# Two tiles' GpSimd transfers moved between the splits of the attention, the first product with V one chunk later, projections one tile earlier

## The edit

Three things. GpSimd does the transfers of slot 2 behind the third split of the sequence and those of slot 3 behind the fifth, where before all of slots 0 to 3 came ahead of the first split (in the first sequence slots 2 and 3 are empty). PE does the product with V of chunk 0 in the round of chunk 4, behind the scores of chunk 4, and those of chunks 1 and 2 in the round of chunk 5; from round 6 on the order is as before. PLAN moves the last tile step of each of the first three sequences into slot 0 of the next one, so the q and k projections are issued one tile earlier. All engines but GpSimd keep the place of slots 2 and 3 in their order.

```diff
-PLAN = ((0, 0, 0, 0, 3, 2, 2, 1, 1, 1, 1, 1),
-        (1, 1, 1, 1, 1, 1, 1, 1, 1, 1, 1, 1),
-        (1, 1, 1, 1, 1, 1, 1, 1, 1, 1, 0, 1),
-        (1, 2, 2, 1, 0, 0, 0, 0, 0, 0, 0, 0))
+PLAN = ((0, 0, 0, 0, 3, 2, 2, 1, 1, 1, 1, 0),
+        (2, 1, 1, 1, 1, 1, 1, 1, 1, 1, 1, 0),
+        (2, 1, 1, 1, 1, 1, 1, 1, 1, 1, 0, 0),
+        (2, 2, 2, 1, 0, 0, 0, 0, 0, 0, 0, 0))
...
             def attend(b, beside):
-                for n in range(4):
+                for n in range(2):
                     beside(n)
                 for c in range(NCH):
                     split(b, c)
+                    if c == 2:
+                        beside(2)
+                    if c == 4:
+                        beside(3)
                 if b:
                     add_y(b)
...
-                    if c >= 3:
-                        n = c - 3
+                    for n in {4: (0,), 5: (1, 2)}.get(c, (c - 3,) if c >= 6 else ()):
                         if n == NCH - 1:
```

## What the kernel has to compute

```python
xn = layernorm(x)
# branch 1: windowed attention (16 heads of 8, window 32) gated against a linear recurrence, then an MLP
n1   = layernorm(xn, ln1_g, ln1_b)
attn = softmax(mask(q @ k.T / sqrt(8))) @ v @ W_O + b_O    # q, k, v = n1 @ W_qkv; each block of 32 sees itself and the one before
s[t] = A * s[t-1] + (n1 @ B_w + u)[t];  y = s @ C_w        # u, g from n1 @ W_ug + b_ug
x2   = xn + sigmoid(g) * attn + (1 - sigmoid(g)) * y
br1  = x2 + gelu(layernorm(x2, ln2_g, ln2_b) @ mlp_W1 + mlp_b1) @ mlp_W2 + mlp_b2
# branch 2: mixture of 8 experts, 2 for each token, each 128 -> 512 -> 128
sel, w = top2(softmax-weighted router(ln(xn)))
br2  = ln(sum_k w_k * expert[sel_k](ln(xn)))  * out_ln_w + out_ln_b
out  = xn + br1 + br2
```

## Baseline

| what | value |
|---|---|
| time, median of 3 runs | 278.6 us (278.25 to 279.1) |
| profiled execution, its own time | 277.38 us |
| its span | 275.6 us |
| PE busy | 201.6 us, 73% |
| DVE busy | 187.0 us, 68% |
| POOL busy | 157.8 us, 57% |
| ACT busy | 142.2 us, 52% |
| mean granted TensorE clock | 0.921 |
| POOL gathers (L497) | 39, 41.3 us, 1060 ns each |
| POOL scatters (L504) | 39, 43.7 us, 1121 ns each |
| POOL splits (L465) | 32, 40.5 us, 1275 ns each |
| chain that ended last | DVE 38%, PE 36%, POOL 11%, issue 7% |

### Its profile

The page is one execution under the profiler, slowest core; times in us unless marked ns, Lnnn a source line. Parts: engine busy times, 40 slices in busy tenths (PEclk is TensorE's granted clock), DMA queues, the critical chain, the costliest instruction groups (busy, mean ns, idle before and its releaser), DMA issues.

```text
span 275.6 us, 5998 instructions
## 1 busy us (share of the span) xinstructions
PE 201.6 (73%) x2151; PEld 150.9 (55%) x2151; DVE 187.0 (68%) x500; ACT 142.2 (52%) x349; POOL 157.8 (57%) x147
## 2 busy tenths in 40 slices
PE   0045502785999998678999997879999958686840
PEld 0032301243999886337699684366997934346440
DVE  3995899997275159796622379976235299788954
ACT  1059550128576888234647794255477832421481
POOL 1530063886277778876656777875542437884330
PEclk9999975797599999997999999979999999889795
DMA  6637002930168987400656976005565007300005
GB/s 201 203 98 208 0 0 92 337 149 5 30 189 267 387 282 191 156 2 10 194 161 188 299 213 207 4 12 174 148 206 195 19 31 222 86 2 1 0 9 143
DMA packets 23023, 36.65 MB, mean 133 GB/s; under 512 B 2833, under 2 KB 16402, under 8 KB 22994
## 3 DMA queue, kind: packets, MB, share of 16 engines
q1 hardware_dynamic: 20498, 31.15, 36.3%
q0 software_dynamic: 2496, 5.12, 6.6%
HBM read 30.56 MB, written 5.70 MB: 132 GB/s over the span
## 4 chain that ended last, share of the span: by engine, by line
DVE 38%; PE 36%; POOL 11%; issue 7%; ACT 3%; DMA 2%; SPq 1%; POOLq 0%; ACTq 0%; DVEq 0%
PE S L897 10%; PE EO L908 10%; DVE smax L1111 4%; DVE sc L1116 4%; POOL expert_rows L504 4%; POOL xg L497 4%; DVE S L1109 3%; DVE pS L1122 3%; PE OV L880 3%; DVE pT L1036 2%; POOL pT L465 2%; DMA x<-in_x 2%; PE XT L889 1%; PE GA L873 1%; PE GB L873 1%
## 5 line engine op out<-in xcount | busy, mean ns | idle before, releaser
L504 POOL DMA_INDIRECT expert_rows<-eo,oid x39 | 43.7, 1121 | 34.5 <-DVE eo L1187 28.4
L497 POOL DMA_INDIRECT xg<-token_rows,gid x39 | 41.3, 1060 | 22.0 <-PE XT L889 10.0
L663 ACT ACTIVATE heT<-S,pk 128x128 f32<-128x128 f32 x156 | 44.6, 375 | 10.8 <-PE S L897 10.3
L465 POOL TENSOR_TENSOR pT<-pS,const 128x512 f32<-128x512 f32 x32 | 40.5, 1275 | 10.0 <-DVE pS L1122 9.9
L1187 DVE TENSOR_TENSOR eo<-EO,pk 128x128 f32<-128x128 f32 x39 | 11.3, 291 | 50.8 <-PE EO L908 45.9
L897 PE MATMUL S<-xeT,pk 128*128 128x128 f32 x312 | 44.7, 290 | 0.0
L807 PE MATMUL S<-kx,qT 128*32 128x256 f32 x512 | 34.8, 397 | 12.0 <-DVE sc L1116 6.8
L908 PE MATMUL EO<-pk,heT 128*128 128x128 f32 x312 | 43.0, 282 | 0.7 <-DVE eo L1187 0.7
L897 PEld LDWEIGHTS S<-xeT,pk 128*128 128x128 f32 x312 | 41.2, 206 | 1.6 <-issue 1.4
L630 ACT ACTIVATE pr<-sc 128x256 f32<-128x256 f32 x32 | 13.4, 418 | 54.1 <-DVE sc L1116 54.1
L908 PEld LDWEIGHTS EO<-pk,heT 128*128 128x128 f32 x312 | 39.6, 199 | 1.1 <-ACT heT L663 0.6
(11 more groups left out here) (185 smaller groups left out, 352.3 us busy)
## 6 DMA issues: line engine op xcount, KB each, us to landing
pk<-in_pk SPq DMA_DIRECT2D x39, 579.0 KB, 5.3
token_rows<-xhat SPq DMA_DIRECT2D x8, 256.0 KB, 3.6
pk<-expert_rows SPq DMA_DIRECT2D x8, 256.0 KB, 4.8
x<-in_x SPq DMA_DIRECT2D x4, 256.0 KB, 3.8
xg<-token_rows,gid POOLq DMA_INDIRECT x39, 4.9
expert_rows<-eo,oid POOLq DMA_INDIRECT x39, 4.6
m<-in_m SPq DMA_DIRECT2D x2, 256.0 KB, 3.5
out<-comb SPq DMA_DIRECT2D x1, 512.0 KB, 3.2
```

Of the source, the lines that this page charges most:

```text
L465: pool.tensor_tensor(pT[:, k, :, :, :].rearrange("p a g s q -> p (a g) s q"), pS[:, k, :, :].rearrange("p a g q -> p (a g) q").unsqueeze(2 ...
L497: pool.indirect_dma_start(xg[:, u, :], None, xh_d, bass.IndirectOffsetOnAxis(ap=gid[:, t:t + 1], axis=0)).then_inc(row_in[u], 16)
L504: pool.indirect_dma_start(es_d, bass.IndirectOffsetOnAxis(ap=oid[:, t:t + 1], axis=0), eo[:, u, :], None).then_inc(row_out[u], 16)
L663: ins = act.activation(heT[:, u, c * P:(c + 1) * P], S[u][:, c * P:(c + 1) * P], ACT.Gelu, bias=pk[:, b1 + c:b1 + c + 1])
```

## Forecast, written ahead of the run

The prediction took DVE to set the pace in the chunks, with GpSimd having almost no room beside it. Its terms, 2.4 + 3.8 + 2.5 - 0.5 = 8.2 us lost, gave 286.8 us, range 282.0 to 290.5.

## Measured

New time over old: 1.048, so slower.

The changed kernel takes 291.8 us (median of 4 runs, 291.4 to 293.0) against 278.4 us: 13.4 us slower, ratio 1.048 (95% interval 1.045 to 1.051). The forecast had the direction, but 8.2 us of the 13.4, and the time lies above its range. Executions of one kernel differ among themselves (the kernel before by 1.5%), and every ratio leaves out those that lie more than 1.5% above the fastest of their kernel.

A forecast was written before the change was run, and what follows sets the result against it.

The forecast's parts named there:

- The forecast's base: In the chunks DVE sets the pace; GpSimd splits for 1.28 us, idles 0.31 us, and a delayed last split delays the rest.
- Second sequence, last split forecast 2.4 us later: Second sequence: splits begin at 112.6 and end near 128.4 us against 126.0, 2.4 us lost despite 1.8 us gained at the start.
- Third sequence, forecast 3.8 us: Third sequence: with two tiles' transfers among the splits, GpSimd ends at 186.1 us instead of 182.3, 3.8 us lost.
- Fourth sequence, forecast 2.5 us: Fourth sequence: only three scatters move, 3.8 us; gaps take up 1.3, so the last split ends 2.5 us later.
- just hidden: After the fourth sequence: the expert rows to be combined come later but stay just hidden, with no term in the sum.
- Projections one tile earlier: Between the chunks: projections one tile earlier move no work off PE, which is busy without a gap: 0 us.
- the first product with V later: First sequence: PE's product with V one round later saves 0 to 1 us.
- The forecast's terms for the transfers: Second, third and fourth sequences: losses of 2.4, 3.8 and 2.5 us from transfers put between GpSimd's splits.

## Review

### Why the direction was right and the size wrong

The main cause of the 13.4 us is that GpSimd's gathers and scatters now stand between its splits, in the one stretch in which GpSimd has no spare time. The kernel before with those transfers moved and nothing else took 290.7 us against 278.6; the changed kernel with only them put back took 276.9 us. The profiled executions of the two kernels lie 14.0 us apart. From the lengths of their stretches, about 7.0 us of that are the transfers in the way of the splits, 3.2 us a longer end, 2.1 us TensorE's clock around the last sequence, and 1.7 us a difference up to the first sequence's last split that executions show without the change too.

**The forecast's base, that in the attention's chunks GpSimd has 0.31 us to spare for each split of 1.28 us and that whatever delays the last split delays all behind it: right.** In the changed kernel GpSimd idles 7.87 us ahead of the first split of the third sequence, then runs without a wait for DVE from the third split on. The time it had in front could not be used, and it was short of it later.

**Second sequence, last split forecast 2.4 us later: 2.0 us in the profile.** The splits take 4.0 us longer; 2.0 us of that come back because the first one no longer stands behind a backlog of transfers.

**Third sequence, forecast 3.8 us: the splits take 3.6 us longer.** That is two tiles' transfers of 2.5 us each, less what the gaps held. The stretch ahead of them was 0.9 us shorter (43.4 against 44.3 us; 43.4 to 44.6 in four other executions with the transfers moved), so 2.7 us are left.

**Fourth sequence, forecast 2.5 us: 3.5 us in the profiled execution, of which 2.3 us are the transfers.** An execution of the changed kernel with another order at its end, in which the granted clock stayed at full, 2.4 GHz, through these chunks, took 14.3 us for the splits against 12.0 before. The other 1.2 us are the TensorE clock. In the changed kernel it was at 0.50 (1.2 GHz) from 234 to 236 us, where 16 score matmuls took 1.98 us in place of 1.07, and again from 244 to 246 us, where 16 took 1.93 us in place of 1.05. This stretch of the profile by slices (PE busy is the first number after the length, PEclk the last before the DMA share), changed kernel:

```profile
232.00:234.00 2.00, 0.17 (x4) 0.17 (x8) 1.93 (x6) 0.19 (x1) 0.00 (x0) 0.94 0.00 0
234.00:236.00 2.00, 2.00 (x24) 0.85 (x24) 1.48 (x5) 0.65 (x2) 0.53 (x1) 0.50 0.00 0
...
244.00:246.00 2.00, 1.70 (x28) 1.02 (x32) 0.42 (x2) 0.42 (x1) 1.84 (x3) 0.50 0.00 0
```

and the changed kernel with the norm ahead of the weighing:

```profile
232.00:234.00 2.00, 1.07 (x16) 0.42 (x16) 1.90 (x5) 0.42 (x1) 0.00 (x0) 1.00 0.00 0
234.00:236.00 2.00, 1.82 (x23) 1.24 (x24) 1.93 (x7) 0.66 (x2) 1.27 (x1) 1.00 0.00 0
...
244.00:246.00 2.00, 0.89 (x28) 0.38 (x24) 1.64 (x5) 0.46 (x2) 1.84 (x2) 1.00 0.10 33
```

The first dip came also with the last sequence's transfers put back (splits 13.1 us against 12.0), so it isn't made by the transfers of that sequence. The second did not come there.

The stretch ahead of this sequence, for which the sum had nothing, was 0.9 us longer (46.8 against 45.9 us), and this is the clock as well. The chunks of the third sequence end at 0.50, and the first expert tile behind them takes PE 3.2 us for its two layers in place of 2.3. The chain of waits in the changed kernel and in the one before:

```profile
189.93 1.71 PE S L900 x8
191.63 1.50 PE EO L911 x8
```

```profile
183.59 1.39 PE S L897 x8
184.98 0.89 PE EO L908 x8
```

The moved transfers do lower the mean clock. It was 0.869 to 0.885 in the four executions of the changed kernel and 0.874 to 0.876 in four of the kernel before with only the transfers moved; it was 0.891 to 0.921 in twenty of the kernel before, and 0.902 to 0.927 in ten of the changed kernel with the transfers put back. (With the norm put ahead of the weighing it spread from 0.862 to 0.903.) What this costs in all was not measured. That it comes of PE's longer waits for the splits, 2.46 and 2.24 us in the third sequence, is likely, but not shown.

**The rows to be combined come later, which the forecast took to stay "just hidden": this is the step that failed.** It carried 0 us in the sum, and the stretch behind the last split grew by 3.2 us. Moving the last scatter behind the fifth split moved the load of the expert rows from 227.4 to 248.0 us and the first weighing from 241.4 to 258.9 us (the splits of that sequence begin 7.3 us later themselves). There it runs beside the last norm. In the trace a GpSimd weighing of 1.87 us and a DVE operation on SBUF of 0.17 us go one after the other: the small ones took 1.83 us, three of them came into the chain, and the norm's power came 14.2 us behind the last split in place of 10.2. Of these 4.0 us the three small operations are 5.0, and half a microsecond is the clock (four output products at 0.50 took 1.23 us in place of 0.72). The long operation that had lain beside a weighing before, and now took 0.70 us in place of 2.22, gave 1.5 back. Behind the power 0.8 us came back as well. The Trainium skill, "SBUF — State Buffer", section "SBUF: two separate sides", says that VectorE and GpSimd share one pair of ports, held by one of them for the whole instruction, when the VectorE operation has two SBUF inputs or runs in a two-port mode; the traces agree, with 1.83 against 0.17 us. They agree in the other direction too: all 32 of DVE's subtractions in the chunks, which read the scores from PSUM, take 0.424 to 0.425 us although most lie beside a split.

With the last sequence's scatters in front again, the stretch behind the last split is 35.3 us, as before, and the whole kernel took 285.9 us: 5.9 us back, which are the transfers and this end together (2.4 and 3.3 us in the profiles). With the norm put ahead of the weighing the small operations were short, yet the end was only 0.3 us shorter, since the four scalings that follow then took 7.49 us beside the weighings. With the weighing cut down to almost nothing and the rows as late as ever, the loss against the same cut in the kernel before was about 8 us in place of 13.4, and the power came 9.2 us behind the last split against 8.7. So what holds up the path to the power is the weighing beside DVE: 5.0 us in the changed kernel, 1.5 us in the one before. It is not the wait for the rows. The clock is a second cause at the end: even with the weighing cut, the end was 35.3 us against 32.7, and all of these 2.7 us are PE's products, most of them at 0.50. How much of the uncut kernel's end behind the power is clock stays open.

**Projections one tile earlier, forecast at nothing, and the first product with V later, forecast at 0 to 1 us gained in the first sequence: a small gain, but not where it was forecast.** Without the moved transfers these two make the kernel 0.7% faster, 276.9 against 278.6 us (0.3 to 1.2%, which is 1 to 3 us). In the profile little of it can lie in the first sequence, whose splits take 12.5 us; in two executions of the old code they took 11.6 and 12.7. In the changed kernel the gain can't be seen: it takes 291.8 us, and the kernel before with only the transfers moved 290.7. With the old order of products the splits of the third sequence took the same 15.6 us.

The sum of what the profile shows is 2.0 + 2.7 + 4.4 + 3.2 us for the second, third and fourth sequence (each with the stretch ahead of it) and the end, and 1.7 us up to the end of the first, 14.0 in all. The 1.7 us are no effect of the change: the first sequence's last split ended at 66.3 us before and at 68.0 us in the changed kernel, but at 69.0 us in the kernel before with only its last weighings cut, whose code is the same up to there. The forecast's terms for the transfers, 8.7 us, compare with 2.0 + 2.7 + 2.3 = 7.0. What it lacked is the end (3.2) and the clock (0.9 and 1.2).

### What to carry to other kernels

An engine that idles a little before every step of a pipeline has no room there: add up its step, its gap and what is to be moved in, against the pace of the slowest engine, before calling an engine half idle. Work that is taken from ahead of a stretch and put into it is not hidden by the idle time it leaves in front. When a transfer moves, follow what it releases to the end of the kernel: here a scatter of 1 us carried the load and a weighing of 7.5 us to a place where DVE and GpSimd can't work at the same time, and turning the order round only moved the clash to the next DVE operation. And look at the granted clock of both kernels: where a change makes PE wait more, its later products can run at half speed, and a sum of waits has no term for that.

### What the runs showed of the hardware

- A DVE operation of 0.17 us that starts together with a GpSimd tensor_tensor of 1.87 us took 1.82 to 1.87 us, and 0.95 us when it started halfway through; four DVE scalings beside four weighings took 7.49 us, beside one 2.70 us, and 1.11 us with nothing beside them. DVE's subtractions, whose first input is in PSUM, kept their 0.42 us beside splits of 1.28 us.
- An indirect gather or scatter of 128 rows mostly holds GpSimd 0.98 us and 0.30 us of issue, in front of the splits and between them alike (single ones took 1.2 to 2.8 us), and DVE's chunk operations beside it kept their 0.40 to 0.43 us.
- The granted clock fell to 0.50 in the chunks of the last sequence in some executions and stayed at 1.00 in others, after the same 2.50 us of idle PE; 16 score matmuls then took 1.98 us in place of 1.07. Its mean over the kernel went from 0.891 to 0.921 down to 0.869 to 0.885 with the transfers between the splits.
